# Both scores of a batch issued together, the second maximum ahead of the second keys' rotation, and the last sum moved into the experts' block

## What was changed

On TensorE the scores of a batch's odd unit come directly behind those of its even unit, ahead of the next batch's ka product, where before they came behind its kt product. On VectorE the maximum of the odd unit comes ahead of the rotation of kt. In the last layer the closing block is dissolved into the experts' block: the rows are read back by SyncE and ScalarE once the last writes of each of the eight ring slots are in; ScalarE weighs the first rows in place, VectorE adds the second rows, weighed, to the running sum, and then the first rows, four tiles in one instruction; the end of the block and the barrier between the two blocks are gone.

```diff
@@ -1704,6 +1704,7 @@
             def tile(t, s, prev=True, nxt=True):
                 n = 1 - s
                 scores(t, s, 0)
+                scores(t, s, 1)
                 pe.wait_ge(S["v"].sem, S["v"].upto(t, 1))
                 if prev:
                     if S["with_bias"].given(t - 2):
@@ -1714,7 +1715,6 @@
                     turn(t - 1, n, UN - 1)
                 keys_t(t, s, 1)
 
-                scores(t, s, 1)
                 if prev:
                     mix(t - 1, n, UN - 1)
                     turn_last(t - 1, n)
@@ -1723,6 +1723,7 @@
                     turn_x(t + 1)
 
                 scores(t, s, 2)
+                scores(t, s, 3)
                 turn(t, s, 0)
                 pe.wait_ge(S["v"].sem, S["v"].upto(t, 2))
                 if nxt:
@@ -1734,7 +1735,6 @@
                 keys_t(t, s, 2)
                 mix(t, s, 0)
 
-                scores(t, s, 3)
                 mix(t, s, 1)
                 values(t, s, 2)
                 if prev:
@@ -1747,6 +1747,7 @@
                     last_values(t + 1, n)
 
                 scores(t, s, 4)
+                scores(t, s, 5)
                 pe.wait_ge(S["v"].sem, S["v"].upto(t, 3))
                 if prev:
                     pe.wait_ge(S["oT"].sem, S["oT"].upto(t - 1))
@@ -1757,7 +1758,6 @@
                 turn(t, s, 3)
                 keys_t(t, s, 3)
 
-                scores(t, s, 5)
                 mix(t, s, 3)
                 pe.wait_ge(S["kt_parts"].sem, S["kt_parts"].upto(t, 4))
                 if nxt:
@@ -1766,6 +1766,7 @@
                 turn(t, s, 4)
 
                 scores(t, s, 6)
+                scores(t, s, 7)
                 pe.wait_ge(S["v"].sem, S["v"].upto(t, 4))
                 if nxt:
                     pe.wait_ge(S["q_parts"].sem, S["q_parts"].upto(t + 1))
@@ -1775,7 +1776,6 @@
                 if nxt:
                     keys_t(t + 1, n, 0)
 
-                scores(t, s, 7)
                 mix(t, s, 5)
                 if nxt:
                     values(t + 1, n, 0)
@@ -2168,9 +2168,9 @@
                     where = (t, j + 1) if j < 3 else (t + 1, 0)
                     if u == 1 and nxt:
                         norm_x(t + 1)
+                    maximum(t, s, u)
                     if odd and (j < 3 or nxt):
                         rotate("kt", 1, kt, kt_sin, *where)
-                    maximum(t, s, u)
                     if u == 5 and nxt:
                         rotate_own(t + 1)
                     if j < 3 or nxt:
@@ -2676,7 +2676,12 @@
         w1, w2, b1, b2, held = r.weights
         place_blocks(nc, sh, r, lambda act: None)
 
-        S = signals(nc, "ge", "xT_turned xT up_made up_kept h_turned hid down_made y_kept placed")
+        S = signals(nc, "ge", "xT_turned xT up_made up_kept h_turned hid down_made y_kept placed summed weighed added_one "
+                    "added")
+        RUN = 4
+        rows_in = [[Signal(nc.alloc_semaphore(name=f"ge_rows_in{k}_{n}"), 16) for n in range(TILES // RUN)]
+                   for k in range(TOP2)]
+        stored = Signal(nc.alloc_semaphore(name="ge_stored"), 16)
         x_in = [Signal(nc.alloc_semaphore(name=f"ge_x_in{s}"), 16) for s in range(RING)]
         y_out = [Signal(nc.alloc_semaphore(name=f"ge_y_out{s}"), 16) for s in range(RING)]
         with ExitStack() as inner:
@@ -2686,9 +2691,19 @@
             xg, yk = sbi("xg", RING, LONG), sbi("yk", RING, D)
             place = inner.enter_context(nc.sbuf_tensor("ge_place", [P, RING], mybir.dt.uint32))
             xT, up_s, hid = sbi("xT", 2, P), sbi("up", 2, K, P), sbi("hid", 2, K, P)
+            picked = sbi("picked", TOP2, TILES, D)
+            parts = ys[0:TOP2 * B * N, :].rearrange("(k t p) d -> p k t d", k=TOP2, p=P)
+            table = out.rearrange("(t p) d -> p t d", p=P)
             ps_x, ps_u, ps_h, ps_y = (inner.enter_context(nc.psum_tensor(f"ge_ps_{n}", [P, 2, WIDE], FP32))
                                       for n in ("x", "u", "h", "y"))
             block = inner.enter_context(nc.Block())
+
+            def read_rows(eng, k):
+                for s in range(RING):
+                    eng.wait_ge(y_out[s].sem, y_out[s].upto(BLOCKS2 // RING - 1))
+                for n in range(TILES // RUN):
+                    eng.dma_start(picked[:, k, n * RUN:(n + 1) * RUN, :], parts[:, k, n * RUN:(n + 1) * RUN, :])\
+                        .then_inc(rows_in[k][n].sem, 16)
 
             @block.sync
             def _(sp):
@@ -2700,6 +2715,12 @@
                     if j % 4 == 0:
                         at = load_four(nc, mybir.EngineType.SP, tab[0:1, 0, :], j, E2 * REGION)
                     sp.dma_start(xg[:, s, :], xs[bass.ds(at[j % 4], BLOCK), :]).then_inc(x_in[s].sem, 16)
+                read_rows(sp, 0)
+                for n in range(TILES // RUN):
+                    sp.wait_ge(S["added"].sem, S["added"].upto(n))
+                    sp.dma_start(table[:, n * RUN:(n + 1) * RUN, :], acc[:, n * RUN:(n + 1) * RUN, :])\
+                        .then_inc(stored.sem, 16)
+                sp.wait_ge(stored.sem, stored.upto(TILES // RUN - 1))
 
             @block.tensor
             def _(pe):
@@ -2781,17 +2802,22 @@
                     if 0 <= j + 1 < BLOCKS2:
                         relu(j + 1)
 
+                read_rows(act, 1)
+                for t in range(TILES):
+                    if t % RUN == 0:
+                        act.wait_ge(rows_in[0][t // RUN].sem, rows_in[0][t // RUN].upto(0))
+                    act.activation(picked[:, 0, t, :], picked[:, 0, t, :], ACT.Copy, scale=share[:, t, 0:1])\
+                        .then_inc(S["weighed"].sem, 1)
+
             @block.gpsimd
             def _(pool):
-                pool.tensor_tensor(acc[:, :, :], acc[:, :, :], x[:, :, :], ALU.add)
+                pool.tensor_tensor(acc[:, :, :], acc[:, :, :], x[:, :, :], ALU.add).then_inc(S["summed"].sem, 1)
                 for j in range(BLOCKS2):
                     s = j % RING
                     pool.wait_ge(S["placed"].sem, S["placed"].upto(j))
                     pool.wait_ge(S["y_kept"].sem, S["y_kept"].upto(j))
                     pool.indirect_dma_start(out=ys, out_offset=bass.IndirectOffsetOnAxis(ap=place[:, s:s + 1], axis=0),
                                             in_=yk[:, s, :], in_offset=None).then_inc(y_out[s].sem, 16)
-                for s in range(RING):
-                    pool.wait_ge(y_out[s].sem, y_out[s].upto(BLOCKS2 // RING - 1))
 
             @block.vector
             def _(dve):
@@ -2831,44 +2857,19 @@
                     if j >= 0:
                         keep_place(j)
                         keep_y(j)
-        release(nc, S.values(), x_in, y_out, [held])
-
-        S = signals(nc, "gg", "halved added")
-        RUN = 4
-        rows_in = [Signal(nc.alloc_semaphore(name=f"gg_rows_in{n}"), 16 * TOP2) for n in range(TILES // RUN)]
-        stored = Signal(nc.alloc_semaphore(name="gg_stored"), 16)
-        picked = sb("picked", TOP2, TILES, D)
-        parts = ys[0:TOP2 * B * N, :].rearrange("(k t p) d -> p k t d", k=TOP2, p=P)
-        with nc.Block() as block:
-            @block.scalar
-            def _(act):
+
+                dve.wait_ge(S["summed"].sem, S["summed"].upto(0))
                 for n in range(TILES // RUN):
-                    act.dma_start(picked[:, 1, n * RUN:(n + 1) * RUN, :], parts[:, 1, n * RUN:(n + 1) * RUN, :])\
-                        .then_inc(rows_in[n].sem, 16)
-
-            @block.vector
-            def _(dve):
-                for t in range(TILES):
-                    if t % RUN == 0:
-                        dve.wait_ge(rows_in[t // RUN].sem, rows_in[t // RUN].upto(0))
-                    dve.scalar_tensor_tensor(acc[:, t, :], picked[:, 0, t, :], share[:, t, 0:1], acc[:, t, :], ALU.mult,
-                                             ALU.add).then_inc(S["halved"].sem, 1)
-                    dve.wait_ge(S["halved"].sem, S["halved"].upto(t))
-                    dve.scalar_tensor_tensor(acc[:, t, :], picked[:, 1, t, :], share[:, t, 1:2], acc[:, t, :], ALU.mult,
-                                             ALU.add).then_inc(S["added"].sem, 1)
-
-            @block.sync
-            def _(sp):
-                for n in range(TILES // RUN):
-                    sp.dma_start(picked[:, 0, n * RUN:(n + 1) * RUN, :], parts[:, 0, n * RUN:(n + 1) * RUN, :])\
-                        .then_inc(rows_in[n].sem, 16)
-                table = out.rearrange("(t p) d -> p t d", p=P)
-                for n in range(TILES // RUN):
-                    sp.wait_ge(S["added"].sem, S["added"].upto((n + 1) * RUN - 1))
-                    sp.dma_start(table[:, n * RUN:(n + 1) * RUN, :], acc[:, n * RUN:(n + 1) * RUN, :])\
-                        .then_inc(stored.sem, 16)
-                sp.wait_ge(stored.sem, stored.upto(TILES // RUN - 1))
-    release(nc, S.values(), rows_in, [stored])
+                    four = slice(n * RUN, (n + 1) * RUN)
```

(9 more changed lines are left out.)

## What the kernel has to compute

```python
# x: (128, 32, 128), ctx: (128, 257, 128); NH = 8 heads of HD = 16
# second cross attention
q_a, q_t = rope(heads(lin(x, W_qa))), rope(heads(lin(x, W_qt)))
k_a, k_t = rope(heads(lin(ctx, W_ka))), rope(heads(lin(ctx, W_kt)))
v_a, v_t = heads(lin(ctx, W_va)), heads(lin(ctx, W_vt))
s_a = einsum('bhtd,bhkd->bhtk', q_a, k_a)
s_t = einsum('bhtd,bhkd->bhtk', q_t, k_t) * sigmoid(gating)
w = softmax(concatenate([s_a, s_t], -1) / sqrt(HD), axis=-1)
out = lin(einsum('bhtk,bhkd->bhtd', w, concatenate([v_a, v_t], 2)), W_o)
# last experts (TOPK = 2, E = 8, hidden width 512)
hid = relu(einsum('td,edf->etf', h, W1) + b1)
out_e = einsum('etf,efd->etd', hid, W2) + b2
return x + einsum('etd,te->td', out_e, ew)   # ew: the two shares of each row
```

## The kernel as it stood

| | |
|---|---|
| time, median of 3 runs | 3292.36 us (3289.56 to 3292.64) |
| the profiled execution's own time | 3307.39 us |
| its span | 3305.5 us |
| busy over the span | PE 81%, PEld 66%, DVE 65%, ACT 48%, POOL 49% |
| second cross attention, scores from first to last | 1492.7 to 2510.4 us |
| PE busy in 1600 to 2400 us | 764.77 of 800 us, granted clock 0.99 |
| DVE busy in the same stretch | 557.25 of 800 us |
| span left after the last row is issued by the experts' block | 37 us |

### Its profile

One profiled execution on the slowest core, in us unless ns is written; L12 is line 12 of the kernel. 1 busy time (PEld: TensorE's weight loads), 2 busy tenths in 40 slices (PEclk: granted clock), 3 DMA queues, 4 the chain that ended last, 5 costly groups with the idle time before them and its releaser, 6 DMA issues. The chain is left out here.

```text
span 3305.5 us, 85854 instructions
## 1 busy us (share of the span) xinstructions
PE 2689.1 (81%) x28352; PEld 2171.6 (66%) x28352; DVE 2159.1 (65%) x5990; ACT 1585.7 (48%) x4669; POOL 1629.5 (49%) x2714
## 2 busy tenths in 40 slices
PE   7999999997666049969999999999996776677595
PEld 4666666665555049957777777777785665555474
DVE  5777777775898426646767676676665555676444
ACT  5666666664555013323344444443344555665242
POOL 3555555552677730037777777776752221232442
PEclk9999999997887569979999999999998898888797
DMA  2000000000111546641111111110100002000123
GB/s 93 26 19 25 20 24 25 19 20 2 44 50 50 205 117 174 172 118 34 36 30 36 29 36 35 30 36 28 35 20 1 2 0 84 15 18 16 48 60 105
DMA packets 156941, 160.16 MB, mean 48 GB/s; under 512 B 22704, under 2 KB 135728, under 8 KB 155952
## 3 DMA queue, kind: packets, MB, share of 16 engines
q1 hardware_dynamic: 85376, 79.95, 8.3%
q0 software_dynamic: 20736, 42.64, 4.3%
q10 hardware_dynamic: 50608, 34.75, 3.3%
HBM read 103.56 MB, written 53.69 MB: 48 GB/s over the span
## 5 line engine op out<-in xcount | busy, mean ns | idle before, releaser
L1944 POOL DMA_INDIRECT y_picked<-f_ys,idy x256 | 246.2, 962 | 309.4 <-POOLq L98 267.2
L1811 ACT ACTIVATE y_prob<-y_ps_s,y_mx 128x514 f32<-128x514 f32 x256 | 176.5, 690 | 452.9 <-DVE y_mx L2019 452.9
L2332 POOL DMA_INDIRECT f_xs<-acc,f_idx x256 | 265.2, 1036 | 131.6 <-issue 80.7
L1096 ACT ACTIVATE x_prob<-x_ps_s,x_mx 128x289 f32<-128x289 f32 x512 | 253.0, 502 | 97.7 <-DVE x_mx L1339 97.2
L1625 PEld LDWEIGHTS y_ps_o<-y_v,y_pT 128*128 128x128 f32 x2048 | 251.2, 193 | 60.2 <-issue 42.6
L1625 PE MATMUL y_ps_o<-y_v,y_pT 128*128 128x64 f32 x2048 | 274.5, 277 | 10.8 <-DVE y_om L2112 9.5
L1339 DVE TENSOR_REDUCE x_mx<-x_ps_s 128x2 f32<-128x578 f32 x256 | 192.5, 752 | 56.5 <-PE x_ps_s L899 56.5
L1819 ACT ACTIVATE y_pT<-y_ps_t 128x512 f32<-128x512 f32 x256 | 152.8, 597 | 141.8 <-PE y_ps_t L1611 141.6
L2019 DVE TENSOR_REDUCE y_mx<-y_ps_s 128x1 f32<-128x514 f32 x256 | 175.8, 687 | 66.4 <-PE y_ps_s L1597 64.5
L1346 DVE COPY x_pT<-x_ps_t 128x512 f32<-128x512 f32 x256 | 175.1, 684 | 46.9 <-PE x_ps_t L913 46.9
L1894 POOL TENSOR_TENSOR y_ka<-y_ka,y_ka_sin 128x257 f32<-128x257 f32 x128 | 139.3, 1088 | 132.2 <-DVE y_ka_sin L2029 132.2
(11 more groups left out here) (495 smaller groups left out, 8426.6 us busy)
## 6 DMA issues: line engine op xcount, KB each, us to landing
fe_xg<-f_xs SPq DMA_DIRECT2D x320, 64.0 KB, 2.1
f_ys<-fe_yk ACTq DMA_DIRECT2D x160, 128.0 KB, 2.3
x_ctxT<-ctx_dram SPq DMA_DIRECT2D x32, 514.0 KB, 3.5
y_ctxT<-ctx_dram SPq DMA_DIRECT2D x32, 514.0 KB, 3.5
f_weights<-w_one_dram ACTq DMA_DIRECT2D x1, 10240.0 KB, 30.0
ge_xg<-g_xs SPq DMA_DIRECT2D x72, 66.0 KB, 1.9
f_xs<-acc,f_idx POOLq DMA_INDIRECT x256
y_picked<-f_ys,idy POOLq DMA_INDIRECT x256, 2.5
```

Of the source, the lines that this page charges most:

```text
L1096: ins = act.activation(prob[:, p, g, :], ps_s[:, gg, 0:KEYS], ACT.Exp, bias=mx[:, p, g:g + 1], accum_out=den[:, s, b, gg:gg + 1])
L1811: ins = act.activation(prob[:, p, :, :], ps_s[:, 2 * p:2 * p + 2, 0:M], ACT.Exp, bias=mx[:, p:p + 1], accum_out=den[:, s, b, p:p + 1])
L1944: pool.indirect_dma_start(out=picked[:, t % 2, k * D:(k + 1) * D], out_offset=None, in_=ys, in_offset=bass.IndirectOffsetOnAxis(ap=idy[:, ...
L2332: pool.indirect_dma_start(out=self.xs, out_offset=bass.IndirectOffsetOnAxis(ap=self.idx[:, t, k:k + 1], axis=0), in_=row, in_offset=None). ...
```

## A guess before measuring

TensorE was taken to set the pace in the second cross attention. Joining gains 38 + 10 us, less 16 lost, net about 32; the end gains 9: 3292 - 32 - 9 = 3251 us, 8 times in 10 within 3225 to 3284.

## Timing with the edit

The edit hardly moved the run time (+0.46%).

The changed kernel takes 3307.59 us (median of 5 runs, 3304.70 to 3310.37) against 3292.36 us before; the ratio is 1.0046, 95% interval 1.0032 to 1.0061. It is slower by 15 us, where 41 us less were forecast.

A forecast was written before the change was run, and what follows sets the result against it.

The forecast's parts named there:

- The step that failed: Second cross attention, VectorE: the odd maximum mostly fits into the kt product's time; about a third of the gain lost, 16 us.
- The other half of that step: Second cross attention: TensorE's values wait for the rotation of kt with only a mix as cover; included in the 16 us loss.
- The gross gain of joining: Second cross attention, TensorE: 128 gaps removed at 0.3 us each, 38 us, plus 10 us from the wait for ka.
- the wait for the rotation of ka: Last batch of each tile: odd scores move into TensorE's wait for ka, worth perhaps 0.3 us per tile, 10 us.
- The end: End of the last layer: 5 us off without the barrier, 4 us with ScalarE sharing the sums; 9 us, all on the path.
- The rival of the forecast: Second cross attention: whole maximum delays the rotation every time, 128 x 0.68 = 87 us, about 3322 us; slower given 0.09.

## Afterwards

### Why the prediction was wrong

**The main cause.** The changed kernel took 3307.6 us, where 3251 were forecast and 3292.4 were measured before. It is slower because VectorE's maximum of the odd unit (0.69 us) was put ahead of its rotation of the second keys, kt. TensorE cannot make the batch's values, or in one batch of the tile the next tile's queries, before that rotation has freed the PSUM tiles. With the rotation put back ahead of the maximum and all else left changed, the kernel took 3266.3 us: the place of that one instruction costs 41 us, more than the rest of the change gains. A maximum shorter by 0.28 us took 26.8 us off in the slow order, and in the other 2.5 us, which is within the spread.

**The step that failed: "Mostly that maximum fits into the time of the kt product; I expect about a third of the gain to be lost, 16 us."** It fits whole in none of the four batches of a tile. Counted from the end of the kt product, as the trace models it, VectorE starts the maximum 0.63 us after it in the first batch, where the norm holds it (it waits 1.01 us for ScalarE's root); 0.06 us after it in the second; 0.03 us ahead of it in the third, behind the weighing of gathered rows (1.21 us); and 0.32 us ahead in the fourth, behind the sum of those rows (1.95 us), a maximum, a rotation and the widening of the queries. Only the second is free of a wait, because two mixes stand there between the kt product and the values. In the others TensorE waits 1.15, 0.55 and 0.49 us per tile for the rotation; with the rotation first, 0.56, nothing and 0.27 us are left. The difference, 1.36 us in 32 tiles, is 44 us beside the 41 measured. The forecast had named the norm and the weighing as the places of loss, but priced them by a share of the gain instead of by laying the VectorE chain of each batch beside TensorE's.

**The other half of that step: "the values wait for it with only a mix as cover".** Right, and also under-priced. Even with the rotation first TensorE waits 0.82 us per tile for it, 26 us in 32 tiles, a wait that the kernel with separate scores and the new end does not show. So the joining nets 16 us (3282.4 us with separate scores and the new end, 3266.3 us with joined ones), where 48 us less a third was forecast.

**The gross gain of joining was sized about right**, at 48 us or 1.5 us per tile. Two units of scores take 1.06 us together, with the gap behind them, and took 1.28 us apart, and the wait for the rotation of ka, one per tile, fell from 1.15 to 0.88 us (0.3 us forecast): 4 x 0.22 + 0.27 = 1.15 us per tile. Counted by the gaps of the weight loads it is more: the 33.6 us ahead of mixes in 25 tiles are gone, 1.6 us per tile with the wait for ka; the gap ahead of the next key product stays, 0.33 us. Of this, 0.82 us go back to the rotation of kt and 0.33 us to a longer wait for ScalarE's transposed probabilities (21.4 us in 26 tiles, 12.4 in 25 with separate scores). The other gaps shift too, so this is no closed account: all waits of the weight loads together fall from 143.7 us in 25 tiles to 129.3 in 26, 25 us in 32 tiles, where the times differ by 16 us and the lengths of the cross attention by 17.

**The end was sized right in its sum, by luck in its parts.** 9 us were forecast, 5 for the barrier and 4 for ScalarE's share of the sums. From the last row's issue to the first sum the trace shows 6.6 us less, but the sums only 2.3 us less, since ScalarE issues eight loads before it weighs and VectorE waits 4.3 us for it; to the end of the span it is 28.6 us instead of 37.4. The kernel with the new end alone took 3282.4 us, 8 us under the executions of the kernel before at the same granted clock (10 us under the median of 3292.4).

**The rival of the forecast had the right mechanism**: new waits behind the maximum outweigh the gains. It took the whole 0.68 us in all 128 batches, 87 us and 3322 us in all; it was 41 us, for in one batch of four two mixes cover it, and in the others 0.22 to 0.59 us of it show. It also kept the gain of joining at 48 us, where 16 were left.

**The sum.** The lengths of the cross attention in the traces, 1009.4 us with separate scores and 992.5 with joined ones, both with the rotation first, and 1032.7 us in the changed kernel, give 17 us gained by the joining and 40 lost by the maximum's place. With the 9 us that the end gained this makes 14 us slower, beside 15 measured. The two parts do not stand alone: with separate scores the maximum's place cost 93 us, not 41.

### What to carry to other kernels

An instruction moved ahead of another on an in-order engine is hidden only if the engine is there early or the engine that it frees has other work long enough; lay the chain of the one (its waits, its side jobs) beside that of the other, batch by batch, and not on average: VectorE was only 68% busy here, and TensorE waited for it in three batches of four. First comes what frees a buffer for the busiest engine, then what feeds an engine that has time. And when work is moved out from between a producer and the reuse of its buffer, it takes its cover with it: count what stays between the two against the time that the freeing takes.

### What the runs showed of the hardware

When two units of scores, each of 64-row matmuls, follow each other, the second unit's weight loads start 0.32 us after the first's, while its matmuls run, and the median matmul of the second unit shows 377 ns instead of 481 ns (ends of matmuls are modelled). The change back to 128-row work leaves TensorE's loads idle for 0.33 us with nothing to wait for. The Trainium skill says in "TensorEngine Tiling (Array Packing)", section "Key Properties", that changing the tiling mode drains TensorE; the 0.33 us gap behind scores, gone where scores follow scores, agrees.

VectorE kept to the order of its program: with the maximum in front, the rotation started at 1789.71 although its input had ended at 1788.48; norm and maximum stood ahead of it. The Trainium skill states this in "PSUM — Partial Sum Buffer", section "Engine vs sequencer instructions" (VectorE's queue is strict FIFO); the trace agrees, by 1.23 us in that place.

A maximum over 256 instead of 514 columns took 0.41 instead of 0.69 us, so half the columns save 0.28 us and not half the time.
